# A fused two-layer vision kernel: the last stage's selection moved one tile forward, and its eight weights scattered into a zeroed matrix

## The chip, the cores and the metric

One core of one Trainium2 chip runs the whole program in one launch. The metric is the device time of one execution in microseconds. Engines are named as in the profile: PE is the matrix engine, DVE the vector engine, ACT the scalar engine, POOL the GpSimd engine, SP the engine that here only issues DMAs (SPq is its queue).

## The reference, cut to what matters

x is (32, 128, 64, 64) in float32: 32 images, 128 channels, 4096 tokens each.

```python
x = x + conv_hermite(layernorm_channels(x))        # layer 0: stage A
t = t + recurrent_sigmoid(batchnorm(W t))          # layer 0: rest of A, stage B
x = x + blur(layernorm_channels(x))                # layer 1: stage C
logits = gate_w @ layernorm(t) + gate_b            # 64 experts x 4096 tokens an image
probs  = softmax(logits, over the tokens)
topv, topi = top_k(probs, 8)                       # eight tokens for each expert
pooled = sum_k x[topi_k] * topv_k                  # gather, weighted sum
h   = gelu([pooled, 1] @ weight1); out = [h, 1] @ weight2       # stage D
outputs[topi_k] += out * topv_k                    # stage E
```

The last line is computed in stage E as a matrix product: for each pair of images (two images x 64 experts = 128 rows) a matrix of 128 x 4096 holds the chosen weights and zeros elsewhere.

## The kernel before

Five stages (A to E) run one after the other; each engine executes `*_a`, `*_b`, ... in turn, and `run_phases` makes every engine wait for all five between stages. An image is cut into 8 tiles of 512 tokens, so there are 256 tiles and 16 pairs of images; a pair is 16 tiles (`PT`), and the tiles of its two images alternate.

Stage A goes over the 256 tiles (Hermite convolution, batch statistics), stage B runs the recurrence over chunks, stage C goes over the 256 tiles again, stage D computes the experts, stage E multiplies the weight matrix of each pair (`prob_dram`) with the experts' outputs and adds x.

The change is in stage C, apart from one store and one memset in stage A. Each engine of stage C has a function `step(r, c, has)` for tile slot c, called in order by `pipeline`, which runs a few steps ahead, then a hardware loop of 32 steps (two pairs), then the rest. So the order of the work on an engine is that of the code; between the engines there are only semaphores. m is c modulo 16, the slot within a pair; the step numbers below are values of m. What the step of slot c does:

- SP (`sync_c`, L911): stores the token rows of tile c-3 (L959), waits for DVE's x3 of tile c and stores it (L966); in odd steps waits for POOL's `root` of this same step and stores it to `root_dram` (L972); in even steps waits until that store has landed and loads it back broadcast to 128 partitions as `rows_c` (L983), for tiles c-4 and c-3; then loads the x tile of slot c+9 (L928), a part of the next pair's y in steps 0 to 7 (L936), and stores `prob` (128 x 4096, 2 MB) in step 14 (L1003).
- PE (`tensor_c`, L1010): gates of tiles c-6 and c-5 (L1032, even steps), turns x3 of tile c-2 (L1040), turns x2 of tile c+5 (L1021), blurs tile c (L1059).
- ACT (`scalar_c`, L1072): in step 6 the exponentials of the pair (2 x 2048 columns); normalises tile c+4 (L1093), copies tokens of tile c-2 and x2 of tile c+5 out of PSUM.
- POOL (`gpsimd_c`, L1118): variance plus epsilon, minus the mean, `root` (a power) and `shift_c` for tiles c-2 and c+5 (L1141 to L1153), then x + y of tile c+7 (L1165). In step 8 the eight indirect loads of the pair's chosen rows (L1175), in step 12 the inverse root for them (L1180, L1182).
- DVE (`vector_c`, L1186): token moments of tiles c-2 and c+5 (L1213, L1222), a partial `max` (L1299) in steps 1, 5, 9 and 13, x3 = blur + x (L1283), the logits of tiles c-6 and c-5 as gates times `rows_c` (L1313, even steps), and `select`, the work of the previous pair's choice.

`select` in DVE: step 5 the top eight values (L1229 to L1234); step 6 their places (`max_index`, L1239) and row numbers; step 8 `match_replace` marks the eight places in the logits (L1245); steps 9 to 12 turn `prob` into the masked matrix, a quarter each (L1253), with the sum's reciprocal and the scaled weights between; step 13 the weighted sum of the gathered rows (L1265 to L1275, called SUM below); step 14 its transpose comes back.

```python
LOGITS_AT = {(2 * q + 6) % PT: q for q in range(IMG_TILES)}
PART_TOP_AT = {9: 0, 13: 1, 1: 2, 5: 3}
MASK_AT = {9: 0, 10: 1, 11: 2, 12: 3}
TOP_AT, EXP_AT, PLACE_AT, MARK_AT, GATHER_AT, CHOSEN_AT, SUM_AT, POOLED_AT, STORE_AT = 5, 6, 6, 8, 8, 12, 13, 14, 14
```

Of the kernel before, what the change touches and what calls it, by code (L numbers as in the profile page):

```python
# [25 lines left out]
P = 128  # L26
# [25 lines left out]
def metaformer(nc, x, herm_w, ffn_w, ffn_v, gamma, beta, blur, gate_w, gate_b, w1, w2, out, scratch):  # L52
# [19 lines left out]
    with ctx:  # L72
# [73 lines left out]
        bn_tmp = sb("bn_tmp", [P, 4], scope=scope_a)  # L146
        scope_a.close()
# [160 lines left out]
        row = sb("row", [P, 8], U32, scope=scope_c)  # L308
        weight = sb("weight", [P, 8], scope=scope_c)
        chosen_rows = sb("chosen_rows", [P, 8, ROW], scope=scope_c)  # L310
# [42 lines left out]
        masked = sem("masked")  # L353
        prob_stored = sem("prob_stored")
# [12 lines left out]
        LOGITS_AT = {(2 * q + 6) % PT: q for q in range(IMG_TILES)}  # L367
        QUARTER = T // 4
        PART_TOP_AT = {9: 0, 13: 1, 1: 2, 5: 3}
        MASK_AT = {9: 0, 10: 1, 11: 2, 12: 3}  # L370
        TOP_AT, EXP_AT, PLACE_AT, MARK_AT, GATHER_AT, CHOSEN_AT, SUM_AT, POOLED_AT, STORE_AT = 5, 6, 6, 8, 8, 12, 13, 14, 14

        def pipeline_c(eng, step):
            pipeline(eng, step, 2 * PT, PT, 7, PT)
# [9 lines left out]
        def coming_pair(r, c):  # L384

            m = c % PT
            pair = 2 * r + c // PT - (1 if m < 6 else 0)
            return (pair if not isinstance(r, int) or 0 <= pair < PAIRS else None), m
# [76 lines left out]
        def sync_a(sp):  # L465
# [6 lines left out]
            for k in range(2):  # L472
                sp.sem_inc(wx_stored[k], 16)

# [8 lines left out]
            def step(r, c, has):  # L483
# [8 lines left out]
                if has(-2):  # L492
# [9 lines left out]
                    sp.dma_start(rstd_rows[:, k, :], rstd_dram[k, :].partition_broadcast(P)).then_inc(rows_loaded[n % 2], 16)  # L502
                n = c - 3
# [9 lines left out]

            for k in range(2):
                sp.wait_ge(x1_stored[k], 16 * (TILES // 2))
                sp.wait_ge(wx_stored[k], 16 + 16 * (B // 2))

        def tensor_a(pe):
            pe.wait_ge(weights_loaded, 80)
            pe.wait_ge(ones_set, 8)  # L520
# [88 lines left out]
        def gpsimd_a(pool):  # L609
            pool.memset(ident[:], 0.0).then_inc(ones_set, 1)  # L610
            pool.memset(centre[:], -1.0 / C).then_inc(ones_set, 1)
            for tile, value in ((minus_half, -0.5), (minus_one, -1.0), (eps_c, 1e-6), (eps_t, 1e-5)):
                pool.memset(tile[:], value).then_inc(ones_set, 1)
            pool.wait_ge(ones_set, 6)
# [296 lines left out]
        def sync_c(sp):  # L911
# [32 lines left out]
            sp.sem_inc(prob_stored, 16)  # L944
# [6 lines left out]
            def step(r, c, has):  # L951
# [45 lines left out]
                pair, m = pair_of(r, c)  # L997
                if pair is not None and m == STORE_AT:
                    sp.wait_ge(masked, 4 * pair + 8)
                    sp.sem_inc(passed, 1)  # L1000
                    dst = (prob_dram[pair, :, :] if isinstance(r, int)
                           else prob_dram[bass.ds(pair, 1), :, :].rearrange("a p n -> p (a n)"))
                    sp.dma_start(dst, prob[:]).then_inc(prob_stored, 16)  # L1003

            pipeline(sp, step, 2 * PT, PT, 9, PT)
            for k in range(4):
                sp.wait_ge(x3_stored[k], 16 * (TILES // 4))
            sp.wait_ge(prob_stored, 16 * PAIRS + 16)

        def tensor_c(pe):  # L1010
# [61 lines left out]
        def scalar_c(act):  # L1072
            def step(r, c, has):
# [7 lines left out]
                if pair is not None and m == EXP_AT:  # L1081
                    act.wait_ge(minus_max_ready, 2 * pair + 2)
                    act.wait_ge(prob_stored, 16 * pair + 16)
# [34 lines left out]
        def gpsimd_c(pool):  # L1118
# [8 lines left out]
            for tile, part, value in ((both_eps, slice(0, SUB), 1e-6), (both_eps, slice(SUB, 2 * SUB), 1e-5),  # L1127
                                      (eps_t8, slice(0, 8), 1e-5), (half8, slice(0, 8), -0.5)):
                pool.memset(tile[:, part], value).then_inc(diag_step, 1)
            pool.wait_ge(diag_step, 8)  # L1130

            def step(r, c, has):
# [22 lines left out]
                if has(7):  # L1155

                    n = c + 7
# [9 lines left out]
                if pair is not None and m == GATHER_AT:  # L1167

                    alone(pool, row_ready, pair + 1)
                    for k in range(4):  # L1170
                        alone(pool, token_stored[k], 16 * 4 * (pair + 1))
                    if not isinstance(pair, int) or pair:
                        alone(pool, pool_step, 9 * pair)
                    for k in range(8):
                        pool.indirect_dma_start(  # L1175
                            out=chosen_rows[:, k, :], out_offset=None, in_=token_dram[(c // PT - 1) % 2][:, :],
                            in_offset=bass.IndirectOffsetOnAxis(ap=row[:, k:k + 1], axis=0)).then_inc(rows_landed, 16)
                if pair is not None and m == CHOSEN_AT:
# [5 lines left out]
            pipeline_c(pool, step)  # L1184

        def vector_c(dve):  # L1186
# [18 lines left out]

            for half in range(2):
                dve.memset(image_base[half * E:(half + 1) * E, :], float(half * T)).then_inc(masked, 2)
            dve.wait_ge(masked, 4)
# [16 lines left out]
            def select(pair, m, slot):  # L1225

                if m == TOP_AT:
                    alone(dve, part_top_ready, 4 * pair + 4)
                    dve.max(top8[:], part_top[:].rearrange("p k n -> p (k n)")).then_inc(top_step, 1)  # L1229
                    dve.wait_ge(top_step, 3 * pair + 1)  # L1230
# [4 lines left out]
                if m == PLACE_AT:  # L1235

                    if not isinstance(pair, int) or pair:
                        alone(dve, rows_landed, 8 * 16 * pair)
                    dve.max_index(place[:], top8[:], logits[:, slot, :]).then_inc(top_step, 1)  # L1239
                    dve.wait_ge(top_step, 3 * pair + 2)  # L1240
# [6 lines left out]
                if m in MASK_AT:  # L1247
                    at = slice(MASK_AT[m] * QUARTER, (MASK_AT[m] + 1) * QUARTER)
                    if MASK_AT[m] == 0:
                        dve.wait_ge(exp_inv_ready, 3 * pair + 1)  # L1250
                        dve.reciprocal(exp_inv[:], exp_sum[:, 2:3]).then_inc(exp_inv_ready, 1)
                        dve.wait_ge(top_step, 3 * pair + 3)
                    dve.scalar_tensor_tensor(prob[:, at], logits[:, slot, at], LOW, prob[:, at], ALU.is_equal, ALU.mult)\  # L1253
                       .then_inc(masked, 1)
                    if MASK_AT[m] == 1:
                        dve.wait_ge(exp_inv_ready, 3 * pair + 2)
                        dst = sum_inv[:, pair:pair + 1] if isinstance(pair, int) else sum_inv[:, bass.ds(pair, 1)]
                        dve.tensor_copy(dst, exp_inv[:]).then_inc(exp_inv_ready, 1)
                        dve.wait_ge(weight_exp, pair + 1)
                        dve.tensor_scalar(weight[:], weight[:], exp_inv[:], None, ALU.mult).then_inc(weight_scaled, 1)  # L1260
# [19 lines left out]
            def step(r, c, has):  # L1280
# [5 lines left out]
                late = pair_of(r, c)[0] is not None and c % PT in (PLACE_AT + 1, MARK_AT + 1)  # L1286
# [9 lines left out]
                if coming is not None and m in PART_TOP_AT:  # L1296
                    k = PART_TOP_AT[m]
                    alone(dve, logits_ready, 8 * coming + 2 * k + 2)
                    dve.max(part_top[:, k, :], logits[:, (c - 6) // PT % 2, k * QUARTER:(k + 1) * QUARTER])\  # L1299
# [3 lines left out]
                if has(-6) and c % 2 == 0:  # L1303

                    n = c - 6
# [264 lines left out]
```

## Time and profile before

| | |
|---|---|
| median of 3 runs | 5206.05 us (5200.95 to 5208.97) |
| the profiled execution, its time | 5170.72 us |
| its span | 5168.9 us |
| stage A | from 0 to 2686 us (stage B's first load, 2686.0) |
| stage C | 3082 to 4630 us (its first load 3082.3; stage D's first 4630.3) |
| stage C, from 3200 to 4300: busy PE / DVE / ACT / POOL | 73% / 81% / 52% / 73% |
| granted TensorE clock there | 0.89 |

Busy time is what an engine spends in instructions, without waits. A row of the timeline gives start, length, engine, line of the kernel, and in brackets the idle time before it with what released it; "issue" there means that nothing in the profile explains the wait. A row of the waits gives the total in us, the number and the longest.

### The profile page before, as it was taken

To read this page: it belongs to the slowest core of one execution; us is meant where nothing else is said; L and a number is where in the kernel's file an instruction comes from. 1 tells how busy PE (TensorE), PEld (TensorE's weight loads), DVE (VectorE), ACT (ScalarE), POOL (GpSimd) and SP (SyncE) were. 2 spreads that over 40 slices of the span, in tenths; PEclk is the share of its full clock that TensorE was granted. 3 is DMA by queue.
4 is the path that set the end of the run, shared out by engine and by line. 5 is a ranking of instruction groups with operands and counts; after the bars stand their busy time and mean duration, and the time that the engine had idled before them with its cause. 6 is when DMAs were issued, how large, how long until landed. Compare 5 with 4: busy or idle time off the path is not lost. (4 is left out here: it accounts for less than half of the span.)

```text
span 5168.9 us, 76836 instructions
## 1 busy us (share of the span) xinstructions
PE 4348.0 (84%) x15697; PEld 2390.1 (46%) x15697; DVE 4088.4 (79%) x12864; ACT 1702.2 (33%) x3755; POOL 2077.1 (40%) x2516
## 2 busy tenths in 40 slices
PE   8999999999999999999969848777776777744777
PEld 4444444444444444444434316555555555522333
DVE  8999999999999999999968647878787888851444
ACT  2222222222222222222217636455554554520000
POOL 3333333333333333333310008777777777730000
PEclk9999999999999999999989968898898988867666
DMA  2333333333333333333349997677676676759899
GB/s 75 109 110 94 109 93 110 92 110 98 104 109 93 108 94 109 93 108 108 95 153 372 399 360 235 218 235 239 221 242 224 225 247 215 233 174 365 351 413 388
DMA packets 497497, 973.39 MB, mean 188 GB/s; under 512 B 111216, under 2 KB 113712, under 8 KB 484848
## 3 DMA queue, kind: packets, MB, share of 16 engines
q1 hardware_dynamic: 492528, 960.58, 55.9%
q0 software_dynamic: 4608, 9.58, 0.7%
q14 instruction: 327, 2.68, 0.2%
q8 instruction: 34, 0.56, 0.1%
HBM read 530.62 MB, written 439.35 MB: 188 GB/s over the span
## 5 line engine op out<-in xcount | busy, mean ns | idle before, releaser
L546 PE MATMUL psum<-basis,herm 128*128 128x512 f32 x4608 | 2147.1, 593 | 0.0
L546 PEld LDWEIGHTS psum<-basis,herm 128*128 128x128 f32 x4608 | 819.8, 191 | 738.0 <-issue 672.0
L702 DVE SCALAR_TENSOR_TENSOR basis<-z,basis 128x512 f32<-128x512 f32 x1792 | 1128.0, 676 | 0.0
L597 ACT ACTIVATE z<-psum 128x512 f32<-128x512 f32 x256 | 153.0, 597 | 1937.2 <-PE psum L532 1937.2
L625 POOL TENSOR_TENSOR rstd<-var_eps,minus_half 128x4 f32<-128x4 f32 x512 | 680.3, 1329 | 40.2
L623 POOL TENSOR_TENSOR var_eps<-moments,eps_t 128x4 f32<-128x4 f32 x256 | 140.9, 550 | 1338.9 <-DVE moments L680 963.5
L1059 PE MATMUL psum<-band,blur_in 128*128 128x320 f32 (+4 forms) x2944 | 667.8, 381 | 0.0
L1059 PEld LDWEIGHTS psum<-band,blur_in 128*128 128x128 f32 x2944 | 545.8, 211 | 114.1 <-issue 23.1
L1093 ACT ACTIVATE blur_in<-blur_in,shift_c,root 128x128 f32<-128x128 f32 x1024 | 421.5, 482 | 452.4 <-POOL shift_c L1153 452.3
L675 DVE BATCH_NORM_STATS2 sub_stats<-psum 128x6 f32<-128x128 f32 x2048 | 452.2, 283 | 2.9 <-PE psum L563 1.7
L1149 POOL TENSOR_TENSOR root<-var_sum,half 128x8 f32<-128x8 f32 (+1 forms) x263 | 424.5, 1614 | 1.8 <-POOL minus_c L1143 0.9
L1165 POOL TENSOR_TENSOR x_ring<-x_ring,y_ring 128x512 f32<-128x512 f32 x256 | 390.5, 1525 | 69.8 <-DMA x_ring<-x_dram 51.1
L1021 PE MATMUL psum<-ident,x_ring 128*128 128x128 f32 x1024 | 187.2, 313 | 269.7 <-POOL x_ring L1165 268.7
L1476 PE MATMUL psum<-prob_in,chosen 64*128 64x512 f32 x512 | 291.8, 850 | 144.3 <-DMA x_in<-x_dram 81.9
L588 ACT ACTIVATE z_tm<-psum,shift,rstd 128x128 f32<-128x128 f32 x1024 | 381.6, 451 | 18.1 <-DVE shift L688 17.8
L822 PE MATMUL psum<-chunk,v_t 128*128 128x512 f32 x624 | 289.3, 624 | 69.8 <-ACT chunk L884 35.3
L1506 DVE TENSOR_TENSOR x_in<-psum,x_in 128x512 f32<-128x512 f32 x256 | 168.3, 688 | 210.1 <-PE psum L1476 208.8
L845 DVE SCALAR_TENSOR_TENSOR chunk<-chunk,norm_a,psum 128x512 f32<-128x512 f32 x316 | 235.1, 747 | 119.4 <-DMA chunk<-wx_dram 47.2
L698 DVE TENSOR_TENSOR basis<-psum,basis 128x512 f32<-128x512 f32 x256 | 176.8, 691 | 127.9 <-ACT basis L599 127.9
L623 POOL TENSOR_TENSOR var_eps<-moments,eps_c 128x4 f32<-128x4 f32 x256 | 140.8, 550 | 321.3 <-DVE moments L680 321.3
L735 DVE TENSOR_TENSOR wx<-psum,rstd_rows 128x512 f32<-128x512 f32 x256 | 263.7, 1030 | 7.7 <-DMA rstd_rows<-rstd_dram 4.8
L1021 PEld LDWEIGHTS psum<-ident,x_ring 128*128 128x128 f32 x1024 | 132.7, 159 | 296.3 <-POOL x_ring L1165 271.5
(139 smaller groups left out, 5252.1 us busy)
## 6 DMA issues: line engine op xcount, KB each, us to landing
chunk<-wx_dram SPq DMA_DIRECT2D x40, 2048.0 KB, 19.7
token_dram<-tokens SPq DMA_DIRECT2D x256, 260.0 KB, 5.0
x_in<-in_x_dram SPq DMA_DIRECT2D x256, 256.0 KB, 3.0
x_dram<-x SPq DMA_DIRECT2D x256, 256.0 KB, 2.0
rstd_rows<-rstd_dram SPq DMA_DIRECT2D x256, 256.0 KB, 3.4
wx_dram<-wx SPq DMA_DIRECT2D x32, 2048.0 KB, 6.6
y_dram<-chunk SPq DMA_DIRECT2D x32, 2048.0 KB, 18.7
x_ring<-x_dram SPq DMA_DIRECT2D x256, 256.0 KB, 4.2
```

The costliest lines, as they stand in the source:

```text
L546: mm = pe.matmul(p_conv[c % 2][:], herm[:, k, :], basis[:, c % 2, k, :], start=(k == 0), stop=(k == DEG))
L588: ins = act.activation(dst[:, at], src[:, at], func, bias=bias[:, j:j + 1], scale=scale[:, j:j + 1])
L625: pool.tensor_tensor(result, added_eps[:, k, :], minus_half[:], ALU.pow).then_inc(ready, 1)
L675: ins = dve.bn_stats(parts[:, k, j, :], src[:, j * P:(j + 1) * P])
L702: dve.scalar_tensor_tensor(basis[:, k, d, :], z2[:, k, :], float(CENTRE[d]), basis[:, k, d - 2, :], ALU.subtract, ALU.mult).then_inc(basis ...
L822: pe.matmul(banks[k], v_t[:], before, start=True, stop=True).then_inc(product_done[k], 1)
L1021: mm = pe.transpose(bank[:, j * P:(j + 1) * P], src[:, j * P:(j + 1) * P], ident[:])
L1059: mm = pe.matmul(p_blur[c % 2][:, lo - first:hi - first], blur_in[:, n % 8, s % SUB * P:(s % SUB + 1) * P], band_cols[:, lo - s * P + P:hi ...
L1093: ins = act.activation(at, at, ACT.Identity, bias=shift_c[:, (n - 5) % 4, j:j + 1], scale=root[:, (n - 5) % 4, j:j + 1])
L1149: pool.tensor_tensor(root[:, c % 4, lo:hi], var_sum[:, k, lo:hi], half8[:, lo:hi], ALU.pow).then_inc(root_ready, 1)
L1165: pool.tensor_tensor(x_rows, x_rows, y_rows, ALU.add).then_inc(x2_ready, 1)
L1476: pe.matmul(banks[t][:], chosen[half, c, :], prob_in[half, c, t * TOK:(t + 1) * TOK], start=True, stop=True).then_inc(spread, 1)
```

## The change

- Stage A: a tile `zeros` (128 x 512) is set once, and SP stores it into `prob_dram` 128 times, once every two tiles, until the whole matrix of all pairs is zero.
- Stage C, choice: `match_replace`, the four masking operations and the 2 MB store of `prob` are gone. ACT writes the unnormalised weights to `weight_raw`; DVE computes `spot`, the flat address of each of the eight elements of a row, and POOL scatters them with eight indirect DMAs of 128 single elements, two in each of steps 8 to 11.
- The eight indirect loads are issued two in each of steps 7 to 10 instead of all in step 8.
- The gates on PE are taken four tiles behind instead of six, the logits on DVE five behind (odd steps) instead of six; SP still loads `rows_c` in its even step. All of the choice moves one step forward: places in step 5, inverse root in step 11, SUM in step 12.
- x + y runs nine tiles in front instead of seven, and the x loads eleven instead of nine.
- Stage E multiplies by `sum_inv` as before.

```diff
-        LOGITS_AT = {(2 * q + 6) % PT: q for q in range(IMG_TILES)}
+        LOGITS_AT = {(2 * q + 5) % PT: q for q in range(IMG_TILES)}
-        PART_TOP_AT = {9: 0, 13: 1, 1: 2, 5: 3}
-        MASK_AT = {9: 0, 10: 1, 11: 2, 12: 3}
-        TOP_AT, EXP_AT, PLACE_AT, MARK_AT, GATHER_AT, CHOSEN_AT, SUM_AT, POOLED_AT, STORE_AT = 5, 6, 6, 8, 8, 12, 13, 14, 14
+        PART_TOP_AT = {8: 0, 12: 1, 0: 2, 4: 3}
+        TOP_AT, EXP_AT, PLACE_AT, SCALE_AT, GATHER_AT, SCATTER_AT, CHOSEN_AT, SUM_AT, POOLED_AT = 4, 5, 5, 7, (7, 8, 9, 10), (8, 9, 10, 11), 11, 12, 13
...
(stage A, SP)
+                if has(0) and c % 2 == 0:
+                    part = c % (2 * IMG_TILES) // 2 * TOK
+                    dst = (prob_dram[c // (2 * IMG_TILES), :, part:part + TOK] if isinstance(r, int) else
...
+                    sp.dma_start(dst, zeros[:]).then_inc(prob_zeroed, 16)
...
(stage C, SP)
-                if has(9) and c >= -1:
+                if has(11) and c >= -3:
-                    if not isinstance(r, int) or c >= 7:
-                        wait_c(sp, gated, r, c - 7)
+                    if not isinstance(r, int) or c >= 5:
+                        wait_c(sp, gated, r, c - 5)
                         sp.sem_inc(passed, 1)
-                    load(r, c + 9)
+                    if not isinstance(r, int) or c >= -3:
+                        wait_c(sp, x2_ready, r, c + 3)
+                        sp.sem_inc(passed, 1)
+                    load(r, c + 11)
...
-                    sp.dma_start(dst, prob[:]).then_inc(prob_stored, 16)
(stage C, PE)
-                if has(-6) and c % 2 == 0:
-                    n = c - 6
+                if has(-4) and c % 2 == 0:
+                    n = c - 4
(stage C, ACT)
-                    act.activation(weight[:], top8[:], ACT.Exp, bias=exp_bias[:]).then_inc(weight_exp, 1)
+                    if not isinstance(pair, int) or pair:
+                        act.wait_ge(scattered, 8 * 16 * pair)
+                    act.activation(weight_raw[:], top8[:], ACT.Exp, bias=exp_bias[:]).then_inc(weight_exp, 1)
(stage C, POOL)
-                if has(7):
-                    n = c + 7
+                if has(9):
+                    n = c + 9
-                if pair is not None and m == GATHER_AT:
-                    alone(pool, row_ready, pair + 1)
-                    for k in range(8):
+                if pair is not None and m in GATHER_AT:
+                    part = GATHER_AT.index(m)
...
+                    for k in range(2 * part, 2 * part + 2):
                         pool.indirect_dma_start(
                             out=chosen_rows[:, k, :], out_offset=None, in_=token_dram[(c // PT - 1) % 2][:, :],
                             in_offset=bass.IndirectOffsetOnAxis(ap=row[:, k:k + 1], axis=0)).then_inc(rows_landed, 16)
+                if pair is not None and m in SCATTER_AT:
+                    part = SCATTER_AT.index(m)
...
+                    for k in range(2 * part, 2 * part + 2):
+                        pool.indirect_dma_start(
+                            out=prob_dram.rearrange("q p n -> (q p n)").unsqueeze(1),
+                            out_offset=bass.IndirectOffsetOnAxis(ap=spot[:, k:k + 1], axis=0),
+                            in_=weight_raw[:, k:k + 1], in_offset=None).then_inc(scattered, 16)
(stage C, DVE)
-                if m == MARK_AT:
-                    alone(dve, exp_ready, 2 * pair + 2)
-                    dve.match_replace(logits[:, slot, :], top8[:], logits[:, slot, :], LOW).then_inc(top_step, 1)
+                if m == SCALE_AT:
+                    alone(dve, exp_ready, 2 * pair + 4)
                     dve.tensor_tensor(exp_sum[:, 2:3], exp_sum[:, 0:1], exp_sum[:, 1:2], ALU.add).then_inc(exp_inv_ready, 1)
...
-                    dve.scalar_tensor_tensor(prob[:, at], logits[:, slot, at], LOW, prob[:, at], ALU.is_equal, ALU.mult)\
-                       .then_inc(masked, 1)
...
-                if has(-6) and c % 2 == 0:
-                    n = c - 6
+                if has(-5) and c % 2 == 1:
+                    n = c - 5
```

## Rows read from the trace of the kernel before

**Rows 1.** The page: the span and the busy times of the engines.

```profile
span 5168.9 us, 76836 instructions
...
PE 4348.0 (84%) x15697; PEld 2390.1 (46%) x15697; DVE 4088.4 (79%) x12864; ACT 1702.2 (33%) x3755; POOL 2077.1 (40%) x2516
```

**Rows 2.** Busy times in a stretch of stage C, ending with clock, DMA share, GB/s.

```profile
3200.00:4300.00 1100.00, 798.88 (x4026) 605.08 (x4025) 889.77 (x3637) 573.46 (x1371) 806.23 (x1053) 0.89 0.72 231
```

**Rows 3.** The waits from 3200 to 4300: total us, times, longest.

```profile
PE psum L1021 <- POOL x_ring L1165: 199.5, 74, 8.1
...
DVE logits L1313 <- issue: 37.7, 12, 4.0
...
DVE logits L1313 <- DMA rows_c<-root_dram: 28.8, 18, 2.9
```

**Rows 4.** DVE's selecting operations by tile and line: ns min/median/max, first and last start.

```profile
L1239 DVE FIND_INDEX8 place<-top,logits x16: 4418/4419/4421, 3216.6 to 4601.7; 128x8 uint32<-128x4096 f32 x16
...
L1245 DVE MATCH_REPLACE8 logits<-top,logits x16: 4409/4410/4415, 3228.3 to 4606.3; 128x4096 f32<-128x4096 f32 x16
...
L1253 DVE SCALAR_TENSOR_TENSOR prob<-logits,prob x64: 1203/1216/2600, 3238.5 to 4614.5; 128x1024 f32<-128x1024 f32 x64
```

**Rows 5.** Timeline of POOL, 4076 to 4107: steps 8 to 13 of one pair.

```profile
4076.84 1.02 POOL L1175 DMA_INDIRECT chosen_rows<-token_dram,row  x1 [0.16 <-issue]
...
4086.86 0.21 POOL L1141 TENSOR_TENSOR var_sum<-mom,both_eps 128x8 f32<-128x8 f32 x1
...
4094.22 0.20 POOL L1141 TENSOR_TENSOR var_sum<-mom,both_eps 128x8 f32<-128x8 f32 x1
...
4103.47 0.19 POOL L1180 TENSOR_TENSOR chosen_var<-chosen_rows,eps_t 128x8 f32<-128x8 f32 x1
...
4105.36 0.20 POOL L1141 TENSOR_TENSOR var_sum<-mom,both_eps 128x8 f32<-128x8 f32 x1
```

**Rows 6.** Timeline of DVE, 4068 to 4150: parts of the same pair.

```profile
4068.86 0.38 DVE L1222 BATCH_NORM_AGGREGATE mom<-parts_c 128x2 f32<-128x6 f32 x4
...
4106.25 0.16 DVE L1265 TENSOR_TENSOR weight<-weight,chosen_root 128x8 f32<-128x8 f32 x1
...
4111.44 0.89 DVE L1213 BATCH_NORM_STATS2 parts_t<-psum 128x6 f32<-128x128 f32 x4
...
4123.53 0.89 DVE L1213 BATCH_NORM_STATS2 parts_t<-psum 128x6 f32<-128x128 f32 x4 [4.73 <-issue]
...
4138.44 0.66 DVE L1283 TENSOR_TENSOR x_ring<-psum,x_ring 128x512 f32<-128x512 f32 x1
...
4141.64 0.66 DVE L1283 TENSOR_TENSOR x_ring<-psum,x_ring 128x512 f32<-128x512 f32 x1
...
4148.11 1.23 DVE L1299 MAX8 part_top<-logits 128x8 f32<-128x1024 f32 x1
```

**Rows 7.** Timeline of SP's queue, 4028 to 4062: root stores and row loads.

```profile
4028.68 0.67 SPq L972 DMA_DIRECT2D root_dram<-root  x1
...
4036.40 1.11 SPq L983 DMA_DIRECT2D rows_c<-root_dram  x2
...
4040.60 0.37 SPq L972 DMA_DIRECT2D root_dram<-root  x1
...
4045.82 1.11 SPq L983 DMA_DIRECT2D rows_c<-root_dram  x2
...
4050.07 0.42 SPq L972 DMA_DIRECT2D root_dram<-root  x1
...
4056.65 1.10 SPq L983 DMA_DIRECT2D rows_c<-root_dram  x2
```

**Rows 8.** Timeline of DVE, 4045 to 4062: the logits that these rows feed.

```profile
4060.66 0.69 DVE L1313 TENSOR_TENSOR logits<-psum,rows_c 128x512 f32<-128x512 f32 x1 [1.29 <-DMA rows_c<-root_dram]
```

**Rows 9.** The page, costliest groups: POOL's root.

```profile
L1149 POOL TENSOR_TENSOR root<-var_sum,half 128x8 f32<-128x8 f32 (+1 forms) x263 | 424.5, 1614 | 1.8 <-POOL minus_c L1143 0.9
```

**Rows 10.** The waits of stage A, 100 to 2550: DVE at its loop ends.

```profile
DVE shift L688 <- issue: 11.0, 13, 1.0
```

More of the change, by code:

```diff
@@ L386, in coming_pair @@
             m = c % PT
-            pair = 2 * r + c // PT - (1 if m < 6 else 0)
+            pair = 2 * r + c // PT - (1 if m < 5 else 0)
             return (pair if not isinstance(r, int) or 0 <= pair < PAIRS else None), m
@@ L996, in step @@
                     load_y(r, c // PT + 1, c % PT)
[L997 to L1002, printed above, removed]
-                    sp.dma_start(dst, prob[:]).then_inc(prob_stored, 16)
-            pipeline(sp, step, 2 * PT, PT, 9, PT)
+            pipeline(sp, step, 2 * PT, PT, 11, PT)
             for k in range(4):
                 sp.wait_ge(x3_stored[k], 16 * (TILES // 4))
-            sp.wait_ge(prob_stored, 16 * PAIRS + 16)
         def tensor_c(pe):
@@ L1072, in scalar_c @@
         def scalar_c(act):
+            act.sem_inc(exp_ready, 2)
             def step(r, c, has):
@@ L1166, in step @@
                 pair, m = pair_of(r, c)
-                if pair is not None and m == GATHER_AT:
-                    alone(pool, row_ready, pair + 1)
[L1170 to L1173, printed above, removed]
-                    for k in range(8):
+                if pair is not None and m in GATHER_AT:
+                    part = GATHER_AT.index(m)
+                    if part == 0:
+                        alone(pool, row_ready, 2 * pair + 2)
+                        for k in range(4):
+                            alone(pool, token_stored[k], 16 * 4 * (pair + 1))
+                        if not isinstance(pair, int) or pair:
+                            alone(pool, pool_step, 9 * pair)
+                    for k in range(2 * part, 2 * part + 2):
                         pool.indirect_dma_start(
@@ L1177, in step @@
                             in_offset=bass.IndirectOffsetOnAxis(ap=row[:, k:k + 1], axis=0)).then_inc(rows_landed, 16)
+                if pair is not None and m in SCATTER_AT:
+                    part = SCATTER_AT.index(m)
+                    if part == 0:
+                        alone(pool, weight_exp, pair + 1)
+                    for k in range(2 * part, 2 * part + 2):
[3 more added lines that the diff above has]
+                            in_=weight_raw[:, k:k + 1], in_offset=None).then_inc(scattered, 16)
                 if pair is not None and m == CHOSEN_AT:
@@ L1238, in select @@
                         alone(dve, rows_landed, 8 * 16 * pair)
+                        alone(dve, scattered, 8 * 16 * pair)
                     dve.max_index(place[:], top8[:], logits[:, slot, :]).then_inc(top_step, 1)
-                    dve.wait_ge(top_step, 3 * pair + 2)
+                    dve.wait_ge(top_step, 2 * pair + 2)
+                    base = line_base[:, pair:pair + 1] if isinstance(pair, int) else line_base[:, bass.ds(pair, 1)]
+                    dve.tensor_scalar(spot[:], place[:], base, None, ALU.add).then_inc(row_ready, 1)
@@ new lines, in select @@
+                    dve.wait_ge(exp_inv_ready, 3 * pair + 1)
+                    dve.reciprocal(exp_inv[:], exp_sum[:, 2:3]).then_inc(exp_inv_ready, 1)
+                    dve.wait_ge(exp_inv_ready, 3 * pair + 2)
+                    dst = sum_inv[:, pair:pair + 1] if isinstance(pair, int) else sum_inv[:, bass.ds(pair, 1)]
+                    dve.tensor_copy(dst, exp_inv[:]).then_inc(exp_inv_ready, 1)
+                    dve.wait_ge(weight_exp, pair + 1)
+                    dve.tensor_scalar(weight[:], weight_raw[:], exp_inv[:], None, ALU.mult).then_inc(weight_scaled, 1)
@@ L1298, in step @@
                     alone(dve, logits_ready, 8 * coming + 2 * k + 2)
-                    dve.max(part_top[:, k, :], logits[:, (c - 6) // PT % 2, k * QUARTER:(k + 1) * QUARTER])\
+                    dve.max(part_top[:, k, :], logits[:, (c - 5) // PT % 2, k * QUARTER:(k + 1) * QUARTER])\
                        .then_inc(part_top_ready, 1)
```

52 lines of the change are left out of this document (27 added, 25 removed).

## The prediction

> **What bounds the kernel now.** I read the page first: its own time is 5170.7 us around a span of 5168.9, 35 us under the median of 5206.05, so a difference worked out here in the profile's time is added to the median. No engine is full over the whole span [rows 1]; stage A is full on PE, and the change hardly touches it, so the question is stage C. There, over 1100 us, DVE is busy 81%, PE 73%, POOL 73% [rows 2]. POOL's 73% includes the issue of its indirect DMAs. The last thing of a pair recurs with the places: sixteen FIND_INDEX8 from 3216.6 to 4601.7 [rows 4] make fifteen periods of 92.3 us, or 5.8 us a tile. That period is what the change has to move: 1 us of it is worth 15 us.
>
> Next the waits [rows 3]. PE waits 199.5 us for POOL's x + y, 17 us in each of the 11.9 periods of that stretch, and DVE waits 66.5 us (5.6 a pair) at the logits, for `rows_c` which SP loads. So three things share the bound: DVE's own work, POOL where it has the indirect DMAs, and the round trip POOL, root_dram, SP, rows_c, DVE.
>
> **What DVE is freed of.** Per pair one MATCH_REPLACE8 of 4.41 and four masks of 1.22 [rows 4]: 9.3 us, 149 us over 16 pairs. If DVE alone were the bound, the kernel would gain that. It comes off steps 8 to 12. In step 8 POOL already has its longest step: eight DMA_INDIRECT from 4076.84 to 4086.86 are 1.25 us each, gaps included, and its usual step is (4094.22 - 4086.86) / 2 = 3.68 us [rows 5].
>
> **What POOL gets.** No row shows a scatter. Its nearest row is the gather, also one descriptor for each of 128 partitions, and I take its 1.25 us. The bounds: half of it (0.63) if the elements make it cheaper, twice (2.5) if they make it dearer. Eight scatters are 10.0 us a pair, so 20 us of indirect DMAs stand in steps 7 to 11. POOL's steps are then: step 7 3.68 + 2.5 = 6.2; steps 8, 9 and 10 3.68 + 5.0 = 8.7 each; step 11 3.68 + 2.5 + 1.9 for the inverse root (4103.47 to 4105.36 [rows 5]) = 8.1. That is 40.3 us in one piece, and it cannot begin before DVE has given the moments of step 7. DVE's SUM, now in step 12, waits for the inverse root at the very end of it (the scatters of step 11 are in front of that root in POOL's order). In between DVE has only about 22 us of work (five steps of 3.2, as 4138.44 to 4141.64 [rows 6], three logits, two `max`), so POOL decides. Before, the same distance, from the end of the moments of step 7 to SUM, was 4106.25 - 4069.24 = 37.0 us with one step more in it [rows 6]. What is queued behind the scatters is POOL's root of the next step; ACT, PE and the blur wait for it, but they have nothing to do for SUM.
>
> **From SUM to the next moments of step 7.** DVE's own work here: SUM 5.2 (4106.25 to 4111.44), ten steps of 3.2, the moments of step 7 with 2.6, five logits of 0.6, two `max` of 1.15 (1.23 from 4148.11, overlapping [rows 6]), FIND_INDEX8 and the small ones 4.75, top eight and pooled 0.95: 50.8 us. PE needs about 4.2 us a tile (798.9 / 1100 x 5.8 [rows 2]), 46 us for these eleven, and is covered.
>
> The floor of the new period is therefore 40.3 + 50.8 = 91.1 us, 1.2 under the old one, with no wait in it. Now the waits. SP's chain is, with [rows 7] and [rows 8]: root store to row load 5.2 (4040.60 to 4045.82) or 6.6 (4050.07 to 4056.65), row load to logits 4.0 (4056.65 to 4060.66), row load to the next root store 4.25 with y loads (4045.82 to 4050.07) and, an estimate without the two y loads of step 0 to 7, 3.1. POOL's root is 2.0 behind the moments (1.61 [rows 9] and two short ones). Before, the rows of SP's even step c were used by DVE in step c+2, now in step c+1: one DVE step of 3.2 us less cover, and the logits already waited 5.6 us a pair. Counted from the moments of step 13 (t = 0): root store 2.3, row load 7.5, logits of step 15 not before 11.5, where DVE would be at 8.0: wait 3.4. The next ones come a chain of SP later each: row load to root store to row load is 3.1 + 5.2 = 8.3, then twice 4.25 and the mean of 5.2 and 6.6, 10.1, with the y loads, while DVE needs 8.2, 7.1 and 8.8 between them (a `max`, none, a `max` and the top eight): waits of 0.2, 3.1 and 1.3. Together 8.0 us. In steps 7 to 13 POOL is later than the rows and no wait adds.
>
> New period: 91.1 + 8.0 = 99.1 us, 6.8 more than 92.3; times 15 is 102 us. To it come: the last pair, whose gathers now stand among scatters, 14 DMA_INDIRECT before the last gather is out where eight were, 6 x 1.25 = +7 us. The start: POOL adds two more tiles before its first root, at most 2 x 1.5 = 3 us, hidden mostly behind the y loads; taken as 0. Minus the 2 MB store of `prob`: it made one chain of SP longer (4028.68 to 4036.40, 7.7 instead of 5.2 [rows 7]), which the chain above already leaves out, and it was in flight at the loop ends: DVE stood 4.73 us there [rows 6], where the loop ends of stage A cost 11.0 / 13 = 0.85 [rows 10]. Seven loop ends of stage C by up to 3.9 are 27 us; since part of that idle time was caught up by the next waits, I take half, -13. Sum: 102 + 7 - 13 = +96, so 5302, rounded to 5300 us.
>
> The Trainium skill, Runtime: NRT & Kernel Launch, section Instruction fetch mechanics, says that a taken branch to a target outside the fetched window forces a DMA fetch before the engine goes on. With the 4.73 us row it agrees; by that rule a stall remains after the change and only its queueing behind 2 MB goes, which is the -13 and not -33.
>
> **What I cost at nothing.** x + y nine in front takes the 17 us a pair off PE's wait, but DVE waited little for PE, and POOL's shift of step c-3 is still needed by the blur of step c; it saves no time where POOL itself is the bound. The bounds: 0 to -2 us a pair. The zero stores in A: 128 issues of about 0.35 us on an SP that mostly waits, and each 256 KB beside six such transfers of the same two tiles; PE and DVE stay the bound there: 0, at most 128 x 0.1 = +13. The memset delays the first matrix work by under 1 us. The wait of SP for `gated` and `x2_ready` has the same distance as before: 0. ACT's and DVE's waits for the last pair's scatters are ten steps off: 0.
>
> **The rivals.**
> (a) The rows are in time. If the chain POOL-SP-DVE gets shorter with the 2 MB less traffic a pair, the 8.0 us of waits vanish: period 91.1, 15 x -1.2 + 7 - 13 = -24: 5182 us. It decides where the waits are under 1.2 us a pair. Against it: the old waits of 5.6 with more cover [rows 3]. Chance 0.12.
> (b) A cheap scatter. At 0.63 us the period is 94.1: +27 + 4 - 13 = +18, 5224; with (a) too it is 86.1, -93 + 4 - 13 = -102, 5104. For it: an element is 4 bytes, a gathered row 520. Against it: the busy time of DMA_INDIRECT is POOL's, and the gathers' 0.94 us hardly vary. Chance 0.15, half of it each way.
> (c) DVE alone is the bound and everything else follows: 15 x -9.3, 5065. The waits in [rows 3] speak against it. Chance 0.03.
> (d) The scatters are dear, 2.5 us each or slow to land so that ordinary transfers are held up: +10 a pair more, 5450. For it: DMA is already 72% busy there [rows 2]. Against it: the root store in pieces of 16 bytes lands within 5.2 us [rows 7]. Chance 0.10.
> The Trainium skill, DMA: Bandwidth & Descriptors, section Specifications, says that below 512 bytes a transfer becomes a read-modify-write; the 1024 elements of a pair are all such. By it the case would be (d); the 16-byte pieces of the root store speak only weakly for it.
>
> **How the numbers follow.** My case has 0.60: 5300, on its own 5240 to 5345 (waits of 4 to 10 us, the loop ends at 0 to -27). The range takes (a) and half of (b) in and leaves (d) and (c) out: 5175 to 5355. A measurement here tells 0.2%, 10 us. Faster: (a) 0.12, half of (b) 0.07 and (c) 0.03, 0.22; the same: the lower edges of my case (0.05) and of (b) (0.03), 0.08; slower: the rest, 0.70.
>
> **What would show it.** FIND_INDEX8 of stage C about 99 us apart instead of 92.3; POOL without a gap from its step 7 to its inverse root, 40 us, with DMA_INDIRECT x256 near 0.94; a wait of DVE for `chosen_root` ahead of the first operation of SUM, of 15 us or more a pair where POOL had been early; waits at the logits near 8 a pair; the time of stage A within 13 us; the loop-end idle of DVE shorter than 4.73. Wrong I am if the period is under 92.3: then the waits did not come, or a scatter costs under 1 us. If POOL is gapless and the period still shorter, DVE's work from SUM on was overcounted.

## The result: 7.8% slower, where 2% was forecast

The changed kernel took 5609.43 us (median of 4 runs, 5601.66 to 5610.97) against 5203.5 us for the kernel before: a ratio of 1.0778 (95% interval 1.0759 to 1.0797), 406 us more (between the two profiled executions it is 440, as that of the kernel before lies 35 us under its median). The forecast was 5300 us with a range up to 5355. The sign is right; the size is four times too small.

The page of the changed kernel: span, busy times, and DVE and the TensorE clock over the 40 slices (stage C is about the slices 22 to 36).

```profile
span 5608.9 us, 77470 instructions
...
PE 4478.9 (80%) x15697; PEld 2462.8 (44%) x15697; DVE 3974.7 (71%) x12785; ACT 1709.0 (30%) x3755; POOL 2193.5 (39%) x2646
...
DVE  8999999999999999998674555555555555551444
...
PEclk9999999999999999999797787777777777787666
```

DVE is busy for 114 us less than before [rows 1], and the span is 440 us longer. In stage C it is busy in 5 tenths of each slice where it had 7 and 8. So the removed work is gone, and what replaced it is waiting. The stages around it did not move: stage B's first load was issued at 2686.0 before and at 2687.0 now, so the zero stores of stage A cost 1 us. Stage C runs from 3083.0 to 5069.0, 1986 us instead of 1548.

The stretch from 3300 to 4900 of stage C, the columns as in [rows 2]:

```profile
3300.00:4900.00 1600.00, 1008.00 (x4500) 739.26 (x4497) 902.21 (x4002) 648.80 (x1538) 997.07 (x1286) 0.76 0.53 160
```

DVE fell from 81% to 56%, PE from 73% to 63%, and the granted clock from 0.89 to 0.76. The places and the scatters, by tile:

```profile
L1267 DVE FIND_INDEX8 place<-top,logits x16: 4417/4418/4422, 3247.4 to 5035.6; 128x8 uint32<-128x4096 f32 x16
...
L1198 POOL DMA_INDIRECT prob_dram<-weight_raw,spot x128: 957/987/1032, 3278.9 to 5061.0; - x128
```

The period of a pair is (5035.6 - 3247.4) / 15 = 119.2 us, against 92.3 [rows 4] and 99.1 forecast. Fifteen times 26.9 is 403 of the 440 us. Another 30 lie ahead of the first places (from the first load of stage C 3247.4 - 3083.0 = 164.4 us, before 3216.6 - 3082.3 = 134.3), where the same waits of PE and DVE already recur. The waits of the same 1600 us, 13.4 periods, answer [rows 3]:

```profile
PE psum L1039 <- DVE logits L1335: 457.0, 104, 11.1
...
POOL var_sum L1153 <- DVE mom L1249: 441.5, 118, 8.8
DVE parts_t L1240 <- PE psum L1047: 255.9, 90, 3.4
...
DVE logits L1335 <- issue: 150.7, 39, 8.8
...
DVE weight L1287 <- POOL chosen_root L1206: 92.1, 14, 7.2
POOL x_ring L1177 <- DMA y_ring<-y_dram: 84.7, 13, 8.4
...
DVE x_ring L1305 <- PE psum L1066: 59.5, 54, 2.5
DVE logits L1335 <- DMA rows_c<-root_dram: 51.3, 32, 2.5
```

Three of them were small or absent before. PE waits 34 us a pair for DVE's logits at its gates (L1039 is the gates' line now). Before it was 2.2 a pair, from 3200 to 4300:

```profile
PE psum L1032 <- DVE logits L1313: 26.0, 21, 2.8
```

DVE waits 19.1 us a pair for PE's turned x3. POOL waits 6.3 us a pair for y. The logits' own waits are (150.7 + 51.3) / 13.4 = 15.1 us a pair instead of 5.6, and the wait for `chosen_root` is 6.9.

How the first two hang together is seen in the timelines of step 7 and the next steps. PE:

```profile
4117.70 1.97 PE L1039 MATMUL psum<-x_ring,gates_c 128*64 128x512 f32 x4 [3.99 <-DVE logits L1335]
4119.60 1.13 PE L1047 MATMUL psum<-ident,x_ring 128*128 128x128 f32 x4
4120.52 1.06 PE L1028 MATMUL psum<-ident,x_ring 128*128 128x128 f32 x4
4121.38 3.22 PE L1066 MATMUL psum<-band,blur_in 128*128 128x128 f32 x12
```

DVE:

```profile
4116.96 0.68 DVE L1335 TENSOR_TENSOR logits<-psum,rows_c 128x512 f32<-128x512 f32 x1
...
4120.77 0.89 DVE L1240 BATCH_NORM_STATS2 parts_t<-psum 128x6 f32<-128x128 f32 x4 [2.44 <-PE psum L1047]
...
4124.91 0.67 DVE L1305 TENSOR_TENSOR x_ring<-psum,x_ring 128x512 f32<-128x512 f32 x1
...
4130.29 0.69 DVE L1335 TENSOR_TENSOR logits<-psum,rows_c 128x512 f32<-128x512 f32 x1 [1.51 <-DMA rows_c<-root_dram]
```

and SP's queue:

```profile
4125.76 0.34 SPq L979 DMA_DIRECT2D x_dram<-x_ring  x1
4126.42 1.11 SPq L996 DMA_DIRECT2D rows_c<-root_dram  x2
```

There is one PSUM bank for the gates (`p_gates`), so PE may write the next gates only when DVE has read the last ones. Before, the gates at the front of PE's even step c waited for the logits at the end of DVE's step c-2, mostly long past. Now they wait for the logits at the end of DVE's step c-1, that is for the newest thing DVE does. Behind the gates in PE's order stand the turned x3, the turned x2 and the blur of this step, which are all that DVE's step c works on. So DVE stands still while PE does gates and turn, and PE stands still while DVE does its step. Then the ring closes once more: DVE's next x3 (4124.91) is stored by SP (4125.76), and only behind that store does SP issue the row load (4126.42), which the next logits wait for (4130.29). From logits to logits that is 13.3 us for two tiles.

### The profile page after: what moved, and what is told of

Its sections match the earlier page's. It is cut to its first block and busy times, and to the rows that moved or that the text cites. A ratio compares the mean times of both kernels' runs of the same rounds, so it can differ in the third digit from the quotient of the medians.

```text
span 5608.9 us, 77470 instructions
## 1 busy us (share of the span) xinstructions
PE 4478.9 (80%) x15697; PEld 2462.8 (44%) x15697; DVE 3974.7 (71%) x12785; ACT 1709.0 (30%) x3755; POOL 2193.5 (39%) x2646
## 5 line engine op out<-in xcount | busy, mean ns | idle before, releaser
L1066 PE MATMUL psum<-band,blur_in 128*128 128x320 f32 (+4 forms) x2944 | 679.9, 386 | 0.0
L1039 PE MATMUL psum<-x_ring,gates_c 128*64 128x512 f32 x512 | 229.2, 987 | 547.9 <-DVE logits L1335 547.9
L1066 PEld LDWEIGHTS psum<-band,blur_in 128*128 128x128 f32 x2944 | 562.5, 218 | 114.8 <-issue 16.5
L1240 DVE BATCH_NORM_STATS2 parts_t<-psum 128x6 f32<-128x128 f32 x1024 | 226.3, 283 | 315.5 <-PE psum L1047 310.3
L601 ACT ACTIVATE z_tm<-psum,shift,rstd 128x128 f32<-128x128 f32 x1024 | 380.7, 451 | 19.1 <-DVE shift L702 19.0
L1039 PEld LDWEIGHTS psum<-x_ring,gates_c 128*64 128x64 f32 x512 | 35.0, 185 | 570.5 <-DVE logits L1335 543.3
```

The source lines that it names most:

```text
L601: ins = act.activation(dst[:, at], src[:, at], func, bias=bias[:, j:j + 1], scale=scale[:, j:j + 1])
L1039: pe.matmul(p_gates[img * E:(img + 1) * E, :], gates_c[:], x_ring[:, (n + img) % PT, :], start=True, stop=True).then_inc(gated, 1)
L1066: mm = pe.matmul(p_blur[c % 2][:, lo - first:hi - first], blur_in[:, n % 8, s % SUB * P:(s % SUB + 1) * P], band_cols[:, lo - s * P + P:hi ...
```

## Experiments

Times of other runs are given as ratios to the kernel before, run beside them on the same chip; 1% is 52 us. The changed kernel is 1.0778.

**The gates moved behind the blur.** One block of PE's step, nothing else:

```diff
 def step(r, c, has):                     # tensor_c
-    if has(-4) and c % 2 == 0:
-        ... gates of tiles c-4, c-3
     if has(-2): ... turn x3
     if has(5): ... turn x2
     if has(0): ... blur
+    if has(-4) and c % 2 == 0:
+        ... gates of tiles c-4, c-3
```

> The changed kernel with one move: PE's gates stand at the end of its step, behind the blur, instead of at its front. The choice stays where the change put it. Theory L (lock): at the front of an even step PE waits until DVE has finished the logits of the step before, because both pairs of gates use one PSUM bank; everything PE gives DVE for that step (turned x3, turned x2, blur) is queued behind it, so DVE and PE take turns. The trace of the changed kernel has PE waiting 457 us there in 1600 us, 34 us a pair. Behind the blur the wait is over when PE comes to it, so the period falls from 119 us by 10 to 20 us: 5310 to 5460 us. Rival R (rows late): what costs is only that rows_c lands late for logits one step sooner; the wait stays in DVE, 5560 to 5610 us. Rival P (POOL's 20 us of indirect DMAs): also no change, 5560 to 5610.

Measured: 5431.81 us, 1.0455 (1.0432 to 1.0478). 3.2% less, 168 us, for the place of one block. The lock is shown; the theories that only the late rows or only POOL cost are not enough. The move does not end every wait there: from 3200 to 4500 PE still waits 153.0 us for the logits at its gates.

**x + y back at seven tiles in front.**

```diff
-    if has(11) and c >= -3: ... wait gated(c-5), x2_ready(c+3); load(r, c + 11)
+    if has(9) and c >= -1: ... wait gated(c-7); load(r, c + 9)            # SP
-    if has(9): n = c + 9
+    if has(7): n = c + 7                                                  # POOL
```

> The changed kernel with x + y back at seven tiles in front and the x loads at nine. Theory Y: at step 7 POOL wants the next pair's whole y, whose last part SP issues only in its own step 7; the trace shows POOL waiting 84.7 us for y in 1600 us, 6.3 us a pair, just ahead of the indirect loads. With the add in step 9 again the wait is gone: the period falls by 3 to 6 us, 5520 to 5565 us. If the lead of nine was worth something (PE waited 17 us a pair for x + y before), the time rises instead, to 5620 or more.

Measured: 5525.77 us, 1.0636 (1.0613 to 1.066): 1.4% less, 74 us. The wait is in the timeline of POOL of the changed kernel:

```profile
4119.65 0.20 POOL L1165 TENSOR_TENSOR shift_c<-minus_c,root 128x4 f32<-128x4 f32 x1
4126.08 1.52 POOL L1177 TENSOR_TENSOR x_ring<-x_ring,y_ring 128x512 f32<-128x512 f32 x1 [6.23 <-DMA y_ring<-y_dram]
4127.77 1.03 POOL L1189 DMA_INDIRECT chosen_rows<-token_dram,row  x1 [0.16 <-issue]
```

With the lead of nine, step 7 adds the first tile of the next pair, which wants all eight parts of y; SP issues the last of them at the end of its own step 7 (here at 4121.01, 1.4 us after POOL's shift began). POOL stands 6.2 us, and the first gather is queued behind it. In the kernel of `y7` no wait for y is left, and the period is (4951.7 - 3249.0) / 15 = 113.5 us, 5.7 less.

**Both moves.**

> Both moves together. If the lock and the y wait are separate costs, the gains add: 5250 to 5400 us. If POOL's indirect DMAs are what bounds the stage once the lock is gone, the y wait in front of them counts in full, and both together gain more than the sum of the two alone. If one hides the other, less.

Measured: 5341.6 us, 1.0282 (1.0259 to 1.0304). 5.0% less, where the two alone sum to 4.65%: they add, to 0.3%, and neither hides the other.

**The choice one step later.** On top of the seven tiles, gates and logits are six behind again (gates at the front of PE's step, as before), and every step of the choice is one later. What is left of the change is the scatters for the masks and the store, the indirect DMAs two a step, and the zero stores.

```diff
-LOGITS_AT = {(2 * q + 5) % PT ...}; PART_TOP_AT = {8: 0, 12: 1, 0: 2, 4: 3}
-... = 4, 5, 5, 7, (7, 8, 9, 10), (8, 9, 10, 11), 11, 12, 13
+LOGITS_AT = {(2 * q + 6) % PT ...}; PART_TOP_AT = {9: 0, 13: 1, 1: 2, 5: 3}
+... = 5, 6, 6, 8, (8, 9, 10, 11), (9, 10, 11, 12), 12, 13, 14
-    if has(-4) and c % 2 == 0: n = c - 4      # PE
+    if has(-6) and c % 2 == 0: n = c - 6
-    if has(-5) and c % 2 == 1: n = c - 5      # DVE
+    if has(-6) and c % 2 == 0: n = c - 6
```

> The changed kernel with gates, logits and the whole choice one step later, as before (gates six behind), and x + y at seven: what is left of the change is the scatters instead of marking, masking and the 2 MB store, the loads two a tile, and the zero stores in stage A. By the prediction's POOL term alone (20 us of indirect DMAs ahead of SUM, a piece of 40.3 us, 50.8 us of DVE behind it, the old waits of 5.6): a period of 96 to 97 us, 5265 us. If DVE's 9.3 us a pair were the bound: 5070 to 5100. If the scatters disturb otherwise: over 5350.

Measured: 5245.48 us, 1.0097 (1.008 to 1.0114), with a period of (4664.6 - 3217.0) / 15 = 96.5 us. The prediction's POOL term stands as a number (96 to 97 us were expected from it). From its timelines, DVE first:

```profile
4114.61 0.38 DVE L1246 BATCH_NORM_AGGREGATE mom<-parts_c 128x2 f32<-128x6 f32 x4
...
4157.02 0.21 DVE L1284 TENSOR_TENSOR weight<-weight,chosen_root 128x8 f32<-128x8 f32 x1 [8.35 <-POOL chosen_root L1203]
```

and the last of POOL's queue ahead of it:

```profile
4152.59 1.03 POOL L1195 DMA_INDIRECT prob_dram<-weight_raw,spot  x1 [0.17 <-issue]
4153.93 0.96 POOL L1195 DMA_INDIRECT prob_dram<-weight_raw,spot  x1 [0.30 <-issue]
4154.90 0.22 POOL L1201 TENSOR_TENSOR chosen_var<-chosen_rows,eps_t 128x8 f32<-128x8 f32 x1
```

From the moments of step 8 to SUM in step 13 it is 42.0 us (40.3 forecast), and DVE stands 8.4 us for an inverse root that is behind the last two scatters. In the 42.0 us DVE is busy for only 20.8 (about 22 forecast). Most of the other 12.9 it waits for PE's turns and blur, above all for the turned x2:

```profile
4136.05 0.89 DVE L1237 BATCH_NORM_STATS2 parts_c<-psum 128x6 f32<-128x128 f32 x4 [3.87 <-PE psum L1025]
```

PE itself waits 4.17 us for POOL's x + y just before that turn (it starts at 4134.89). So a part of POOL's delay reaches DVE through PE and not through `chosen_root`.

**The rows taken out of the question.** DVE multiplies the gates by a tile of ones and waits for no `rows_c`; SP goes on storing root and loading the rows.

```diff
-    wait(dve, rows_c_loaded[n // 2 % 2], ...)
-    dve.tensor_tensor(logits[...], p_gates, rows_c[:, n // 2 % 2, :], ALU.mult)
+    dve.tensor_tensor(logits[...], p_gates, rows_one[:], ALU.mult)
```

In the kernel with both moves (gates behind the blur, seven tiles, choice sooner):

> The kernel of gates_last_y7 (choice one step sooner, 5342 us) with DVE multiplying the gates by a constant tile of ones and not waiting for rows_c; SP still stores root and loads rows_c. Left out: the scale of the logits. If the 96 us between gates_last_y7 and late_choice (5245) are the rows that land late for the sooner logits, they go: 5220 to 5260. If they come from something else in the sooner choice (gates behind the blur, SUM before its neighbours), it stays near 5340.

Measured: 5202.41 us, 1.003 (1.001 to 1.005), a little less than expected. In the kernel with the later choice:

> The same constant tile in the kernel of late_choice (5245 us). Its waits for rows_c are 30.8 us in 1200 us, 2.4 us a pair: at most 35 us go, 5210 to 5245. Together with rows_const this says what the sooner step costs without any rows: by the theory of late rows the two are within 15 us of each other.

Measured: 5194.0 us, 1.0019 (1.0009 to 1.0029). Without rows the two are 0.1% apart; with rows they were 1.85% apart (1.0282 and 1.0097). So, with the gates behind the blur, the sooner choice costs only through `rows_c`. The waits at the logits in 1200 us of the two kernels with rows say the same. Both moves:

```profile
DVE logits L1332 <- DMA rows_c<-root_dram: 82.2, 47, 3.4
DVE logits L1332 <- issue: 64.8, 23, 4.2
```

and the later choice:

```profile
DVE weight L1284 <- POOL chosen_root L1203: 94.5, 12, 9.1
...
DVE logits L1332 <- DMA rows_c<-root_dram: 30.8, 23, 2.3
...
DVE logits L1332 <- issue: 15.7, 7, 3.2
```

12.6 us a pair (1200 / 102.6 = 11.7 periods) against 3.7. The rows cost more there than I had expected of `rows_const_late` too: 0.8%, 40 us, where at most 35 were named.

**The lock without late rows.** The same tile of ones in the kernel of `y7`, gates at the front:

> The kernel of y7 (choice sooner, gates at the front of PE's step, 5526 us) with the constant tile instead of rows_c (left out: the scale of the logits). Against rows_const (gates behind the blur, 5202) it gives the lock without any late rows. If the lock costs by itself (DVE's logits, then gates, turn, DVE's moments, in a ring): 60 to 150 us above rows_const, 5260 to 5350. If it was only late rows handed on to PE: within 30 us of rows_const, 5200 to 5230.

Measured: 5391.93 us, 1.0371 (1.0354 to 1.0389), against 1.003 with the gates behind the blur: 3.4%, 177 us. I had put it at 60 to 150. The lock is a cost of its own, as large as with the rows in (1.0636 against 1.0282, 3.5%); late rows only stood in the same ring. Its waits in 1200 us:

```profile
PE psum L1039 <- DVE logits L1335: 227.7, 88, 4.7
DVE parts_t L1241 <- PE psum L1047: 161.6, 73, 3.1
```

**The scatters left out** (the chosen elements are not written), in the kernel of the later choice:

```diff
-    pool.indirect_dma_start(out=prob_dram..., in_=weight_raw[:, k:k + 1], ...).then_inc(scattered, 16)
+    pool.sem_inc(scattered, 16)
```

> late_choice without the eight scatters a pair (the elements aren't written, so the weight matrix stays zero); all else stays. By the prediction's price of 1.25 us each and POOL as the bound ahead of SUM (DVE waits 94.5 us for chosen_root in 1200 us, 7.9 us a pair), six of the eight stand in front of chosen_root: the wait of 7.9 goes, 5 to 8 us a pair, 5120 to 5170. If POOL is no bound, 5230 to 5250. If DVE's 9.3 us a pair come through in full, 5060 to 5100.

Measured: 5089.42 us, 0.9813 (0.9797 to 0.9828). 2.8% less than with them, 148 us, 9.2 us a pair; the eight take 8 x 1.28 = 10.2 us of POOL's time. It fell lower than expected.

**The scatters behind the inverse root**: four in step 13, where DVE has SUM, two each in steps 14 and 15.

```diff
-    SCATTER_AT = (9, 10, 11, 12), two each, in front of CHOSEN_AT = 12
+    scatters in steps 13 (four), 14 (two), 15 (two), behind the block of CHOSEN_AT
```

> late_choice with the scatters moved behind the inverse root: four in step 13, where DVE has its 5 us of SUM, two each in steps 14 and 15; the gathers stay two a step in 8 to 11. By the theory that POOL's queue ahead of chosen_root sets the place of SUM, DVE's wait for chosen_root goes and the kernel comes near late_noscatter: 5130 to 5190, faster than before. If POOL's total work is the bound, wherever the scatters stand, 5230 to 5260.

Measured: 5140.56 us, 0.991 (0.9896 to 0.9924): two thirds of the scatters' price is given back, with not one instruction less. DVE's wait for `chosen_root` in 1200 us went from 94.5 to 56.2, so not all of it had been the scatters.

**The gathers one step sooner on top of it**, in steps 7 to 10:

> scatter_late with the gathers one step sooner (two each in steps 7 to 10), the inverse root still in step 12. DVE waits 56.2 us for chosen_root in 1200 us there, 4.3 us a pair. If POOL's queue from step 8 on is what delays the root, the last gather's place matters little and the time is 5130 to 5150; if the piece of gathers can start sooner because the places are known at the end of step 6, 1 to 3 us a pair are gained, 5095 to 5125.

Measured: 5133.23 us, 0.9875 (0.9859 to 0.9892). It is the fastest kernel of the study that computes everything, 1.25% under the kernel before. The wait for `chosen_root` is nearly gone, as the second theory had it, but the time is the first theory's: only 0.35% came of it, 1.1 us a pair where the wait fell by 4. Other waits took most of it over.

```profile
DVE weight L1283 <- POOL chosen_root L1193: 8.4, 12, 1.8
```

POOL is busy 83% there (997.38 of 1200 us), more than any other engine.

**Two edits of the kernel before.** Marking and masking left out, `prob` stored unmasked:

> The kernel before without match_replace and the four masking operations (left out: prob is stored unmasked). Prices what DVE's 9.3 us a pair are worth where nothing is put in their place. If DVE is the bound: 149 us less, near 5035. By the prediction's reading that POOL's ten gathers' time in steps 8 to 12 (about 30 us in one piece against DVE's 31) and the rows share the bound: only 1 to 4 us a pair, 5120 to 5170.

Measured: 5165.36 us, 0.9942 (0.9925 to 0.9958): of DVE's 149 us of work only 30 are time, 2 us a pair. And its eight gathers two a step instead of eight in step 8:

> The kernel before with its eight indirect loads issued two in each of steps 8 to 11 instead of all in step 8; nothing else. POOL's total up to the inverse root in step 12 is the same, so if only the sum ahead of SUM counts: 5175 to 5195, no change. If the 10 us in one block hold up shift_c for ACT and PE: up to 3 us a pair gained, 5140 to 5170.

Measured: 5214.37 us, 1.0028 (1.0016 to 1.0039), 15 us slower, a little over what was expected of either theory. DVE waits for `chosen_root` 40.1 us in 1200 us there, a wait that the kernel before has not:

```profile
DVE weight L1266 <- POOL chosen_root L1183: 40.1, 12, 4.4
```

My reading, not tried apart: the sum ahead of the inverse root is the same, but a gather in step 11 cannot be issued until DVE has given the moments of step 11, while all eight in step 8 ran beside DVE's marking.

## Why the prediction was wrong

The loss of 7.8% splits so: the lock of PE and DVE 3.2 to 3.5%, POOL's wait for y 1.4% (5.0% both), the rows for the sooner logits 1.85%, and 1.0% for the rest. Set against the steps of the prediction:

- **PE "is covered".** This is the step that failed, and the largest term. I counted PE's busy time, 4.2 us a tile, against DVE's and found it smaller. I did not look at what PE waits for at the head of its step, though the diff shows it: the gates' wait is for the logits two tiles back, at has(-4) instead of has(-6) on PE but only has(-5) instead of has(-6) on DVE, so PE's step c waits for DVE's step c-1 and no longer for c-2. Since PE's step c in turn feeds DVE's step c, that leaves no slack at all. What a waiting instruction holds up behind it was written out for POOL and not for PE. Worth 168 to 184 us, in either setting. Nor is the busy time of PE a constant: for the same 15697 matrix operations it is 4348.0 us before and 4478.9 in the changed kernel, as the clock is lower where PE stands (last section).
- **"The wait of SP ... has the same distance as before: 0", "x + y nine in front ... saves no time".** The x loads do keep their distance; y does not. The add moved from step 9 to step 7 while the y loads stayed in steps 0 to 7. I priced the edit as nothing or a gain; it costs 74 us.
- **The waits for the rows, 8.0 us a pair.** The mechanism is right and the size too small: 12.6 in the kernel with both moves, 96 us against the later choice. The chain that I counted began at root; the second entry to it is that SP issues the row load behind the x3 store of the same step, so it also waits for DVE's blur of the step before the logits (4124.91, 4125.76, 4126.42, 4130.29 above). One chain into a queue was traced, not each wait in front of it. Without the lock and the y wait, the period is (4766.5 - 3227.9) / 15 = 102.6 us where 99.1 was forecast.
- **POOL's 20 us in one piece.** Right in size: a DMA_INDIRECT of single elements takes 0.99 us and 1.28 with its gap (1.25 taken); the piece is 42.0 us (40.3). In the changed kernel it is 50.0 (from 4116.47 to 4166.45), since the y wait stands in it, so POOL is not without a gap there, as was forecast. Nor did the wait for `chosen_root` of 15 us or more a pair come: it is 6.9 in the changed kernel and, in `late_choice`, 94.5 / 12.4 = 7.6, where the rest of the piece reaches DVE as waits for PE. `late_choice` at 96.5 us is this term nearly alone, and moving the scatters out of the piece gave 1.9% back.
- **DVE's freed 9.3 us a pair are not worth 149 us.** Right: 30 us, by `before_nomask`. Rival (c) is out.
- **The loop ends, -13.** About right in size, about 10. Where the 2 MB store is still made, DVE's idle time at the loop end is 4.7 to 4.8 us in the kernel before and 4.6 to 5.0 in `before_nomask`, which has no marking and no masks:

```profile
4125.86 0.89 DVE L1213 BATCH_NORM_STATS2 parts_t<-psum 128x6 f32<-128x128 f32 x4 [5.02 <-issue]
```

  Without the store it is 3.0 to 3.8 us at the six loop ends each of `late_choice`, `late_noscatter` and `scatter_late`, from 3300 to 4500. Two of `late_choice`:

```profile
3578.96 0.89 DVE L1237 BATCH_NORM_STATS2 parts_t<-psum 128x6 f32<-128x128 f32 x4 [3.15 <-PE psum L1044]
3975.84 0.89 DVE L1237 BATCH_NORM_STATS2 parts_t<-psum 128x6 f32<-128x128 f32 x4 [3.28 <-issue]
```

  That is about 1.4 us less, by seven loop ends 10 us. Most of what remains is PE's turn of x3, which ends at 3578.26 ahead of the first of these rows; in the kernel before it had ended at 4121.26, 2.3 us before DVE went on at 4123.53. The Trainium skill, Runtime: NRT & Kernel Launch, section Instruction fetch mechanics, says that a taken branch whose target is outside the fetched window has to wait for a DMA that fetches it; the 2.3 us agree with that, but no run shows the fetch itself, or that it queued behind the store.
- **The tail, +7; stage A, 0 to +13.** From the last places to stage D it is 5069.0 - 5035.6 = 33.4 us against 28.6, +4.8. The working had a slip: the gathers stand ahead of the scatters of each step, so the last gather is the twelfth DMA_INDIRECT and not the fourteenth (+5), and SUM waits for the inverse root, which is behind all sixteen (+10), while the marking and masking have gone from the tail. That the sum comes near is partly luck. Stage A +1.
- **The start, taken as 0.** It cost 30 us, most of it by the same lock: the first places are at 3247.4 in the changed kernel, at 3228.8 in `gates_last` and at 3217.0 in `late_choice`.
- **Rivals.** (d), the only one with a higher time, named dear scatters; they are not. The scatters land within 5.8 us at most in the changed kernel, and what `late_choice` gains without them (9.2 us a pair) is no more than POOL's time for them (10.2). The Trainium skill, DMA: Bandwidth & Descriptors, section Specifications, says that below 512 bytes a transfer is a read-modify-write; no run here shows a cost of it. What was missing among the rivals was one about an order of instructions.

What is left open: the later choice without scatters is 1.9% under the kernel before, and masks (0.6%) and loop ends (0.2%) are not all of that. The rest fits the 2 MB store gone from a DMA load of 72%, but it is not shown: root stores land in 3.3 us in the changed kernel, where they took 5.0, yet that kernel is also slower and loads the DMA less (53%). No run took the store alone away. And no run tells how much of the lock's price is the waiting itself and how much the lower clock.

## What to carry to other kernels

When a step is moved, read each semaphore wait it brings along as a distance in steps between the two engines, before and after, and list what stands behind it in its queue: here one wait went from two steps back to one, and held up the operations that the releasing engine itself needed next. Moving a producer sooner and its consumer sooner by a different amount changes that distance even where both look "sooner". An engine that has become the longest queue should do the work that nobody waits for last: the same eight scatters cost 148 us in front of an awaited operation and 51 us behind it.

## What the runs showed of the hardware that I had not expected

In the changed kernel PE's four gate operations took 1.97 us after PE had stood for DVE for 3 us or more, where in a kernel without such a stand they take 1.08, as here in the kernel before:

```profile
4136.81 1.08 PE L1032 MATMUL psum<-x_ring,gates_c 128*64 128x512 f32 x4
```

The turns of x3 behind them took 1.13 us, and 0.68 behind a full blur. The granted clock was 0.50 from 4117.7 to 4121.3, over the gates and both turns, and 1.00 from 4124.5 to 4127.0; over the long stretch it was 0.76, against 0.89 before. So PE's operations are at half speed, 1.2 instead of 2.4 GHz, at just the place where DVE waits for them, and the lock feeds on itself. Breaking it brought the clock from 3300 to 4500 from 0.77 to 0.82 (`gates_last`) or, between `y7` and both moves, from 0.78 to 0.86, and there PE's busy time fell by 104 us (4501.8 to 4398.1), the kernel's by 184. And an indirect DMA costs POOL the same whether it moves 128 rows of 520 bytes (0.97 us) or 128 elements of 4 bytes (0.99).
